# First graph layer: router logits as eight extra columns of the feature and attention matmuls, and one normalisation in place of two

### Which function is being tuned?

```python
x = x + _L0_gnn_ref(_layernorm(x), adj, ...)
x = x + _L0_ffn_ref(_layernorm(x), ...)
...
# _L0_gnn_ref
h = einsum('bnf,of->bno', x, W)
e = leaky_relu((h @ a_src)[:, :, None] + (h @ a_dst)[:, None, :], 0.2)
h_prime = einsum('bij,bjo->bio', softmax(where(adj == 0, NEG_INF, e)), h)
# _L0_ffn_ref (xt is already a layer norm; xn normalises it once more)
logits = xt @ Wr + br
top_p, top_idx = top_k(softmax(logits), 2)
xn = (xt - mu) * rsqrt(var + 1e-05)
y[e] = gelu((xn * ln_g[e] + ln_b[e]) @ W1[e] + b1[e]) @ W2[e] + b2[e]
```

### What was edited?

The feature matrix of the first layer, w_feat, has 144 columns in place of 128. Eight columns in front are the router weights with their mean over the features taken off (the matrix `centre` does this), eight behind are the feature weights times those. One matmul of the normalised input gives the input's share of the logits, the features and the features' share of the logits; the attention matmul carries the last along, so that the residual sum yields unscaled logits in eight more columns of x1w. The input's share is first multiplied by the input's deviation, std1, and the sum later by the reciprocal deviation. The transposes of xt, its copies, the logits' matmuls and their copy fall away in the first layer. The second normalisation is folded into the first by a second reciprocal root, of variance times (1 + eps) plus eps squared, computed in the same instructions; xt is then what is packed. The packing moves ahead of the next block's attention sum, and the scatter's signal comes from the slots. The two weights of a row now stand in front of its features. The function of the statistics, which both layers use, adds eps in a step of its own. The set-up gains a load ahead of others, two small matmuls and three copies.

```diff
@@ set-up
+            pe.wait_ge(wr_in, 16)
+            nc.tensor.matmul(bank[3][:, 0:NE], centre[:, :], wr[0][:, :], start=True, stop=True).then_inc(wrc_ps, 1)
+            pe.wait_ge(wrc_sb, 1)
+            nc.tensor.matmul(bank[4][:, 0:NE], gw[0][:, :], w_feat[:, 0:NE], start=True, stop=True).then_inc(wrc_ps, 1)
             pe.wait_ge(set_sb, 1)
...
+            V.tensor_copy(w_feat[:, H_AT:H_END], bank[1][:, 0:P])
             V.tensor_copy(gwT[1][:, :], bank[1][:, P:2 * P]).then_inc(vec_ready, 1)
+            dve.wait_ge(wrc_ps, 1)
+            V.tensor_copy(w_feat[:, 0:NE], bank[3][:, 0:NE]).then_inc(wrc_sb, 1)
+            dve.wait_ge(wrc_ps, 2)
+            V.tensor_copy(w_feat[:, H_END:H_END + NE], bank[4][:, 0:NE])
@@ TensorE
-                    if not first:
+                    if not first and L == 1:
                         logits(L, n - 1)
                     transpose_exps(L, n)
                     attention(L, n)
+                    if L == 0 or not first:
+                        pe.wait_ge(SL[L].x_done if L == 0 else SL[L].rinv_ready, n + 1)
                     if not first:
-
-                        pe.wait_ge(SL[L].x_done if L == 0 else SL[L].rinv_ready, n + 1)
                         ranks(L, n - 1)
                     if not last:
                         transpose_input(L, n + 1)
                         features(L, n + 1)
-                    transpose_x1(L, n)
+                    if L == 1:
+                        transpose_x1(L, n)
@@ ScalarE
-                copy_bank(3, h_sb, 0)
-                copy_bank(3, h_sb, 1).then_inc(s.hs_sb, 1)
+                for h, t, m in h_parts[L]:
+                    last = nc.scalar.activation(h_sb[:, t:t + m, 0 if L == 0 else H_AT:H_W - 1 if L == 0 else H_END], h, ACT.Copy)
+                last.then_inc(s.hs_sb, 1)
...
                     attention(L, n, first)
-                    if L == 1 and not first:
+                    if not first:
                         high_parts(L, *block_at(i, d - 1))
...
-                    if not first:
-                        if L == 0:
-                            expert_norm(L, n - 1)
-                            high_parts(L, *block_at(i, d - 1))
...
-                    copy_transposed(n, s.xtT_ps, xtT, s.xtT_sb)
+                    if L == 1:
+                        copy_transposed(n, s.xtT_ps, xtT, s.xtT_sb)
@@ VectorE, statistics
-                V.scalar_tensor_tensor(m2s[:, w], stat[:, w, 2], EPS * D, stat[:, w, 5], ALU.add, ALU.add)
+                V.tensor_tensor(m2s[:, :], stat[:, :, 2], stat[:, :, 5], ALU.add)
...
-                ch.did(V.scalar_tensor_tensor(ve[:, w], mdif2[:, w], D / 4.0, m2s[:, w], ALU.mult, ALU.add))
+                ch.did(V.scalar_tensor_tensor(m2s[:, :], mdif2[:, :], D / 4.0, m2s[:, :], ALU.mult, ALU.add))
+                pause()
+                last = V.tensor_scalar(ve[:, w], m2s[:, :], EPS * D, None, ALU.add)
+                if both is not None:
+                    w = slice(0, 2 * TILES)
+                    last = V.tensor_scalar(ve[:, TILES:], m2s[:, :], 1.0 + EPS, EPS * EPS * D, ALU.mult, ALU.add)
+                ch.did(last)
                 pause()
...
+                if std is not None:
+                    V.scalar_tensor_tensor(std[:, :], ve[:, w], 1.0 / D, rstd[:, :], ALU.mult, ALU.mult)
@@ VectorE, attention sum, routing, packing
+                if L == 0:
+                    V.tensor_tensor(xin[q][:, :, X_END:TILE_W], h_sb[:, :, 0:NE], bc(std1[q][:, :]), ALU.mult)
...
+                    last = V.scalar_tensor_tensor(x1w[q][:, t, X_AT:X_AT + width], att, rinv[:, t:t + 1],
+                                                  xin[q][:, t, X_AT:X_AT + width], ALU.mult, ALU.add)
...
+                if L == 0:
+                    logit = lg
+                    ch.did(V.tensor_tensor(lg[:, :, :], x1w[q][:, :, X_END:TILE_W], bc(rstd_both[:, 0:TILES]), ALU.mult))
+                    yield
...
-                    if not first and L == 1:
+                    if not first:
                         ch.did(low_parts(L, n - 1, (q + 1) % 2))
                     placing = iter(()) if first else places(L, n - 1, (q + 1) % 2)
                     if not over:
                         add_attention(L, n, q, turn, placing)
                     finish_steps(placing)
-                    if not first and L == 0:
-                        low_parts(L, n - 1, (q + 1) % 2).then_inc(s.slots_ready, 1)
```

More of the change, by code:

```diff
@@ L30 @@
 ROW_W = D + 2
+X_AT = 2
+X_END = X_AT + D
+TILE_W = X_END + NE
+H_AT = NE
+H_END = H_AT + D
+H_W = H_END + NE + 1
 NO_TOKEN = 4 * N_TOK
@@ L152, in gnn_moe_kernel @@
         w_stage = sb("w_stage", [P, NE * 512])
-        xin = [sb(f"xin{q}", [P, TILES, ROW_W]) for q in range(2)]
+        xin = [sb(f"xin{q}", [P, TILES, TILE_W]) for q in range(2)]
         yin = [sb(f"yin{q}", [P, TOP, TILES, D]) for q in range(2)]
         adj_in = [sb(f"adj_in{q}", [P, TILES, NODES], I32) for q in range(2)]
-        stat = sb("stat", [P, 2 * TILES, 6])
-        msum, mdif, m2s, mdif2, mean, ve, nt1, nt2, nt3 = (
-            sb(n, [P, 2 * TILES]) for n in ("msum", "mdif", "m2s", "mdif2", "mean", "ve", "nt1", "nt2", "nt3"))
+        stat = sb("stat", [P, TILES, 6])
+        msum, mdif, m2s, mdif2, mean = (sb(n, [P, TILES]) for n in ("msum", "mdif", "m2s", "mdif2", "mean"))
+        ve, nt1, nt2, nt3 = (sb(n, [P, 2 * TILES]) for n in ("ve", "nt1", "nt2", "nt3"))
         half_bits = sb("half_bits", [P, 2 * TILES], I32)
-        rstd1, nmr1 = sb("rstd1", [P, 2 * TILES]), sb("nmr1", [P, 2 * TILES])
+        rstd1, nmr1 = sb("rstd1", [P, TILES]), sb("nmr1", [P, TILES])
         rstd2, nmr2 = sb("rstd2", [P, TILES]), sb("nmr2", [P, TILES])
+        rstd_both = sb("rstd_both", [P, 2 * TILES])
+        std1 = [sb(f"std1_{q}", [P, TILES]) for q in range(2)]
         xn = sb("xn", [P, TILES, D])
@@ L176, in gnn_moe_kernel @@
         pair_eT = sb("pair_eT", [P, TILES, P])
-        h_sb = sb("h_sb", [P, TILES, D + 1])
+        h_sb = sb("h_sb", [P, TILES, H_W])
+        w_feat = sb("w_feat", [P, H_W - 1])
+        centre = sb("centre", [P, P])
         rinv = sb("rinv", [P, TILES])
@@ L180, in gnn_moe_kernel @@
         lg_raw = sb("lg_raw", [P, TILES, NE])
-        x1w = [sb(f"x1w{q}", [P, TILES, ROW_W]) for q in range(2)]
-        xff = sb("xff", [P, TILES, D])
+        x1w = [sb(f"x1w{q}", [P, TILES, TILE_W]) for q in range(2)]
         pay = [sb(f"pay{q}", [P, TILES, ROW_W]) for q in range(2)]
@@ L198, in gnn_moe_kernel @@
         warm = sb("warm", [P, 2])
-        fin_x = [t[:, :, :] for t in (*xin, *x1w, *pay)] + \
+        fin_x = [t[:, :, 0:ROW_W] for t in (*xin, *x1w, *pay)] + \
                 [w_stage[:, k * TILES * ROW_W:(k + 1) * TILES * ROW_W].rearrange("p (t w) -> p t w", w=ROW_W) for k in range(2)]
@@ L224, in gnn_moe_kernel, with in_tiles @@
         lg_ps = bank[7][:, 0:TILES * NE]
[L225 to L230, removed]
+        rank_ps = [bank[b][:, 64:64 + TILES * NE] for b in (5, 7)]
+        tot_ps = [bank[b][:, 128:128 + NE] for b in (5, 7)]
+        def in_tiles(parts, width):
+            return [(bank[b][:, at:at + m * width].rearrange("p (t d) -> p t d", d=width), t, m) for b, at, t, m in parts]
+        att_w = [D + NE + 1, D + 1]
+        att_parts = [in_tiles(((5, 0, 0, 3), (6, 0, 3, 3), (1, 0, 6, 2)), att_w[0]),
+                     in_tiles(((5, 0, 0, 3), (6, 0, 3, 3), (7, 128 + NE, 6, 2)), att_w[1])]
+        att_tile = [[att[:, k, :] for att, t, m in parts for k in range(m)] for parts in att_parts]
+        h_parts = [in_tiles(((3, 0, 0, 3), (4, 0, 3, 3), (7, 0, 6, 2)), H_W - 1),
+                   in_tiles(((3, 0, 0, 4), (4, 0, 4, 4)), D)]
+        h_tile = [[h[:, k, :] for h, t, m in parts for k in range(m)] for parts in h_parts]
         cst_in, vec_in, gw_in, rt_in = sem("cst_in"), sem("vec_in"), sem("gw_in"), sem("rt_in")
@@ L277, in load_x @@
                 if L == 0:
-                    sp.dma_start(xin[q][:, :, 0:D], tok3(x, n)).then_inc(SL[L].x_in[q], 16)
+                    sp.dma_start(xin[q][:, :, X_AT:X_END], tok3(x, n)).then_inc(SL[L].x_in[q], 16)
                 else:
-                    sp.dma_start(xin[q][:, :, :], tok3(x1_buf[0], n)).then_inc(SL[L].x_in[q], 16)
+                    sp.dma_start(xin[q][:, :, 0:ROW_W], tok3(x1_buf[0], n)).then_inc(SL[L].x_in[q], 16)
             def store(L, n, q):
                 sp.wait_ge(SL[L].x1w_ready, n + 1)
-                sp.dma_start(tok3(x1_buf[L], n), x1w[q][:, :, :]).then_inc(SL[L].stored[q], 16)
+                sp.dma_start(tok3(x1_buf[L], n), x1w[q][:, :, 0:ROW_W]).then_inc(SL[L].stored[q], 16)
             stages = [(out_v[0], NE * HID[0]), (hid_v[0], NE * HID[0]), (out_v[1], NE * HID[1]), (hid_v[1], NE * HID[1])]
@@ L490, in features @@
                 for t in range(TILES):
-                    last = nc.tensor.matmul(bank[3 + t // 4][:, (t % 4) * P:(t % 4 + 1) * P], xnT[:, t, :], w_h[:, :],
-                                            start=True, stop=True)
```

(93 more changed lines are left out.)

60 lines of the change are left out of this document (22 added, 38 removed).

### What did one profiled run look like?

One profiled execution on the slowest core, in us unless ns is written; L12 is line 12 of the kernel. 1 busy time (PEld: TensorE's weight loads), 2 busy tenths in 40 slices (PEclk: granted clock), 3 DMA queues, 4 the chain that ended last, 5 costly groups with the idle time before them and its releaser, 6 DMA issues.

```text
span 983.1 us, 24105 instructions
## 1 busy us (share of the span) xinstructions
PE 674.4 (69%) x6269; PEld 576.2 (59%) x6270; DVE 762.1 (78%) x2908; ACT 512.4 (52%) x1145; POOL 547.3 (56%) x544
## 2 busy tenths in 40 slices
PE   3777777735499999999357787887207887777400
PEld 2666666635399999999346665665205665555300
DVE  5788888776299999999478999997535877787458
ACT  2576667732377777777225566556205555555200
POOL 0016666677267777767400466666762777777710
PEclk9977777755699999999757677677557999999755
DMA  8473323223233223324625455432233333333889
GB/s 218 117 151 100 98 89 87 68 71 112 55 89 86 84 82 85 90 84 116 170 59 138 121 149 144 115 88 65 78 107 80 108 96 97 100 101 101 225 229 284
DMA packets 168825, 111.48 MB, mean 113 GB/s; under 512 B 30307, under 2 KB 157738, under 8 KB 168777
## 3 DMA queue, kind: packets, MB, share of 16 engines
q1 hardware_dynamic: 151496, 77.04, 30.6%
q0 software_dynamic: 17280, 33.87, 10.3%
HBM read 60.32 MB, written 52.36 MB: 115 GB/s over the span
## 4 chain that ended last, share of the span: by engine, by line
PE 39%; issue 17%; DVE 14%; POOL 12%; ACT 12%; DMA 4%; SPq 1%; POOLq 1%; DVEq 0%; ACTq 0%
PE bank L585 10%; PE bank L599 9%; POOL row_buf L428 6%; POOL y_buf L436 6%; PE bank L505 4%; PE bank L468 4%; ACT xt L660 4%; PE bank L531 3%; PE bank L487 3%; ACT xn L660 2%; DVE x1w L953 2%; DVE xin L904 2%; PE bank L571 2%; ACT xff L660 2%; PE bank L484 2%
## 5 line engine op out<-in xcount | busy, mean ns | idle before, releaser
L428 POOL DMA_INDIRECT row_buf<-pay,slot x256 | 254.8, 995 | 253.3 <-DVE slot L1015 89.0
L436 POOL DMA_INDIRECT y_buf<-g_y,g_dst x284 | 292.3, 1029 | 136.9 <-issue 89.9
L585 PE MATMUL bank<-g_xT,w 128*128 128x256 f16 x1278 | 169.3, 279 | 0.8 <-issue 0.3
L773 ACT ACTIVATE g_xT<-bank 128x512 f16<-128x512 f16 x142 | 84.8, 597 | 162.8 <-PE bank L571 157.7
L585 PEld LDWEIGHTS bank<-g_xT,w 128*128 x1278 | 118.9, 100 | 20.0 <-issue 2.1
L571 PE MATMUL bank<-ident,g_in 128*128 128x128 f16 x568 | 57.5, 226 | 81.4 <-DMA g_in<-row_buf 67.2
L780 ACT ACTIVATE xn<-bank,b_cols 128x256 f32<-128x256 f32 x216 | 86.9, 474 | 25.5 <-PE bank L585 18.0
L599 PE MATMUL bank<-w,g_h 128*128 x1260 | 85.4, 220 | 20.3 <-DVE g_y L1174 20.2
L599 PEld LDWEIGHTS bank<-w,g_h 128*128 128x128 f16 x1260 | 76.5, 98 | 29.2 <-issue 26.7
L780 ACT ACTIVATE xt<-bank,b_cols 128x256 f32<-128x256 f32 x210 | 84.5, 475 | 15.3 <-PE bank L585 12.2
L571 PEld LDWEIGHTS bank<-ident,g_in 128*128 128x128 f16 x568 | 37.2, 100 | 90.9 <-issue 73.2
(11 more groups left out here) (168 smaller groups left out, 1394.3 us busy)
## 6 DMA issues: line engine op xcount, KB each, us to landing
g_in<-row_buf SPq DMA_DIRECT2D x142, 130.0 KB, 2.2
yin<-y_buf SPq DMA_DIRECT2D x24, 512.0 KB, 5.9
x_buf<-x1w SPq DMA_DIRECT2D x16, 520.0 KB, 5.2
xin<-x_buf SPq DMA_DIRECT2D x10, 520.0 KB, 5.5
y_buf<-g_y,g_dst POOLq DMA_INDIRECT x284
xin<-in_x_dram SPq DMA_DIRECT2D x8, 512.0 KB, 4.2
adj_in<-in_adj_dram SPq DMA_DIRECT2D x16, 256.0 KB, 3.0
row_buf<-pay,slot POOLq DMA_INDIRECT x256, 2.4
```

The source lines that it names most:

```text
L428: pool.indirect_dma_start(row_buf[L][:, :], bass.IndirectOffsetOnAxis(ap=slot[q][:, k, t:t + 1], axis=0), pay[q][:, t, :], None).then_inc( ...
L436: pool.indirect_dma_start(y_buf[L][:, :], bass.IndirectOffsetOnAxis(ap=g_dst[k][:, t:t + 1], axis=0), g_y[k][:, t, :], None, bounds_check= ...
L585: last = nc.tensor.matmul(dst, w[:, bass.ds(e * (2 * HID[L]) + (wp * HID[L] + c * P), P)], g_xT[q][:, xp, :], start=(m == 0), stop=(m == 2))
L773: nc.scalar.activation(g_xT[q][:, :, :], x_ps[q], ACT.Copy).then_inc(s.gT_sb, 1)
```

### How fast was the old version?

| what | before |
|---|---|
| median of three runs | 986.04 us (983.68 to 986.63) |
| span of the profiled execution | 983.1 us |
| TensorE busy | 674.4 us (69%) |
| VectorE busy | 762.1 us (78%) |
| ScalarE busy | 512.4 us (52%) |
| GpSimd busy | 547.3 us (56%) |
| first layer's scatters, first and last start | 68.7 and 252.4 us |
| granted TensorE clock from 80 to 130, from 130 to 180 us | 0.73, 0.72 |

### What was expected?

First-layer turns were bound by a 23.85 us chain through all engines, above the scatters' 20.8 us floor. Gains of 14.7 and about 4 us, less 1.5 and 2.7, gave about 15 us: 971 us, between 961 and 981.

### Faster or slower?

The edit saved 1.0% of the run time.

The changed kernel takes 974.98 us (median of 4 runs, 973.78 to 977.64) against 985.91 us for the kernel before (4 runs). The ratio is 0.9897, with a 95% interval of 0.9875 to 0.992: 1% faster. The profiled execution spans 973.5 us, 9.6 us less than the one before.

The account below looks back on a forecast made before the run.

Parts of the forecast that it names:

- the turn's whole saving, 2.1 us: First layer's block loop: 4.07 us of copies and logits leave, exponentials of 2 times 0.63 us and about 0.7 us join.
- the second normalisation and the packed copy: First layer's loop: taking these off the chain was counted as little gain, since ScalarE then waits for VectorE's statistics.
- the 14.7: First layer's loop: 14.7 us gained over seven blocks, at 2.1 us a block.
- The wait that was to replace the second pass: First layer's loop: ScalarE waits for VectorE's statistics, which begin at the same x1w and take about as long.
- the way to the other side: First layer's transposes: TensorE's low clock takes 1.80 us to 3.6, eating nearly the whole block gain; slower 0.04.
- The price named for it, 988 us: Whole kernel: end time if the low clock holds through the transposes, with start and second-layer costs added.
- the 4 us of the first scatter: First layer's start: first scatter about 4 us sooner, as low-half packing no longer stands behind the whole statistics.
- The scatters' floor: GpSimd in the first layer's loop: 16 scatters of 0.99 us plus 0.3 us issue, about 20.8 us per block.
- the folded weights: Start of the kernel: folding the router weights costs about 1.5 us.
- longer statistics: Second layer: sixteen statistics each longer by 0.17 us, costing 2.7 us.

### Why the time came out as predicted, and the reason did not

**The total was right.** Some 15 us less were forecast (971 us, between 961 and 981) and 10.9 us less were measured (974.98 against 985.91 us). A turn here is a pass of the first layer's block loop, from one start of the residual sum x1w to the next; there are seven.

**The main cause is that the second pass over the tile went, with its late packing. That the logits went gave less: 3.2 us over seven turns by itself, and 6.3 us beside the other, through TensorE's clock.** With only the second pass put back, and the logits still in the extra columns, the kernel took 987.67 us, no faster than the kernel before (985.31 us beside it). VectorE's work rose from about 18.8 to 20.5 us per turn: eight statistics of xt (1.6 us) stood on its own path again, and it waited 1.2 us for ScalarE's packed copy (the high halves of the packed rows). Even a turn at a clock of 0.84 then took 22.9 us in place of 20.7 to 20.9.

**The step that failed.** The prediction gave the turn's whole saving, 2.1 us, to the logits and the copies ahead of them. It counted little for the second normalisation and the packed copy, because ScalarE would wait for VectorE's statistics instead. With the logits gone and the second pass there, the seven turns took 159.9 us against 163.1, so 3.2 us of the 14.7 came. With both gone they took 150.4. The wait that was to replace the second pass did not come onto the path: the chain of a short turn holds no normalisation of ScalarE.

The prediction followed the chain that ended last through TensorE and ScalarE, and did not ask how full VectorE was on the same stretch. In the turn before, from 128.58 us, VectorE was busy for 20.15 of 23.83 us and waited three times (start us, us, instruction, idle before it and for what):

```profile
137.94 1.23 DVE L992 SCALAR_TENSOR_TENSOR pay<-xff,pay 128x1024 f16<-128x1024 f32 x1 [1.43 <-ACT pay L713]
...
146.84 0.24 DVE L965 COPY pay<-tok_run 128x8 f32<-128x8 f32 x1 [0.52 <-ACT lg_raw L675]
...
151.99 0.30 DVE L947 RECIPROCAL rinv<-bank 128x3 f32<-128x3 f32 x3 [0.51 <-PE bank L505]
```

Only the last two waits, for the logits and the attention, could go with the logits. That leaves 22.8 us, an estimate from these rows, and two turns with only the second pass put back took 22.9 and 23.0 us. The packed copy's wait and the second statistics had to go for more.

The logits put back alone, with their result unused, cost nothing in turns at a clock of 0.84 (20.8 to 20.95 us). The kernel took 979.73 us, 4.8 us more, and in its profiled execution four turns in place of two ran at a low clock.

The Trainium skill's Perfetto Trace Analysis (Identifying the Most-Contended Engine) advises to find the engine with the highest occupancy and to optimise that one first, and to judge TensorE by the busy share of its weight loads. This case's turn agrees: VectorE, at 20.15 us against 16.05 for TensorE's weight loads (18.91 for its matmuls) and ScalarE's 16.71, was the one whose relief counted.

**The size per turn was near by luck.** 2.1 us a turn were forecast and (163.1 - 150.4) / 7 = 1.8 us measured. That is a mean of three kinds: four turns that gained about 3 us (20.6 to 20.9 us), two that gained 0.5 (23.3 us), and the first, which was 19.9 us before and lost 0.7.

**The low clock was named as the way to the other side, and part of it came.** In the two long turns the granted clock was 0.56, close to the lower of its two levels, 1.2 GHz of 2.4, and eight score matmuls took 1.90 us in place of 1.03. VectorE then waited 3.08 us for the copied scores in place of 0.74. The forecast had the loss elsewhere, in eight transposes that would go from 1.80 to 3.6 us. They took 1.97 us in a long turn and 1.09 in a short one, so the 1.80 us of before were already near the slow pace. The price named for it, 988 us, took all seven turns as low and left out the 4 us of the first scatter.

48 idle-time matmuls per turn, whose result is not used, brought all turns to 20.0 to 21.7 us and the kernel to 969.67 us, 5.3 us less. The scatters' floor, put at 20.8 us (its terms give 16 x 1.29 = 20.6), was reached there: GpSimd had no wait for rows or slots left. The Trainium skill's TensorE: Matmul & The Clock Gate (HAM oscillation — how this bites in real kernels) describes bursts of matmuls with waits between them whose clock falls back to the lower level in each wait. Turns at 0.56 among turns at 0.75 to 0.84 fit this in part, as here only two turns of seven were low.

**The first scatter.** It was forecast 4 us sooner and came 0.8 us sooner (67.9 against 68.7 us). The packing did move as argued: the first scatter starts 1.1 us after the first slots, against 6.2 before. Behind the last turn it shows too: from the last x1w to the first group load it takes 51.4 us in place of 55.3, and 56.1 with the second pass and its late packing put back. But the first slots themselves came 4.3 us later (66.8 against 62.5), since the first x1w was 3.5 us late. 1.5 us were forecast for the folded weights, and up to the first normalisation they cost 1.6 us (18.18 against 16.55), of which 1.35 us stand ahead of the copy of the score weights (12.57 against 11.22). The other 1.9 us lie between there and the first x1w, where the sum had nothing. The first block's feature matmuls took 3.96 us with 144 columns in place of 2.92 with 128, but 3.27 and 3.52 us in two other kernels with the same 144 columns, and in the five kernels with the new set-up the first x1w started anywhere from 38.9 to 40.6 us. So the width alone does not explain it, and the cause stays open.

**The second layer.** 2.7 us of longer statistics were forecast, and its seven turns did lose 3.0 us, but not to the statistics: with eps added there as before, in no step of its own, they took 169.3 us against 169.4. About 2 us sit in one turn (26.55 against 24.47 us), in which VectorE pauses for 2.76 us without a releaser in the profile. What causes that pause stays open.

### What carries over to other kernels?

When several engines are 70 to 85% busy in a loop's turn, the chain that ended last is only one of several of nearly equal length: add up, for each engine, its own path through the turn with its waits, before giving a gain to one stretch. Removing work from the engine with the longest path shortens the turn; removing it from another only widens that engine's gaps. Here taking out the logits alone gave 3.2 us over seven turns where 14.7 were forecast. Watch TensorE's clock as well: it was steady before and moved from turn to turn with the logits gone, the second pass gone, or both. Cut the trace by turns and put the granted clock beside each length, since a mean turn can be a mix of two kinds.

### What did the runs show of the hardware that was not expected?

- Work that nobody needs made the kernel faster: 48 float16 matmuls per turn in TensorE's idle stretches, whose result is not used, raised the granted clock from 0.56 in the low turns to 0.84 or 0.91, and took the time from 974.98 to 969.67 us.
- Taking work from TensorE did not settle its clock. Before, six turns ran alike at 0.71; with less work, turns at 0.75 to 0.84 and at 0.56 mixed. Putting the logits' work back did not settle it either: turns at 0.84 and at 0.63 to 0.64 alternated.
- The second layer lost 3.0 us by a change that left its work nearly alone, most of it in one pause of VectorE of 2.8 to 3.0 us. It is in the changed kernel and in the three with one thing altered that reached the second layer's first x1w by 514 us (logits back, TensorE kept busy, statistics shortened). It is in neither of the two that reached it at about 522 us (the kernel before, and the one with the second pass back).
